# Spreading half jobs evenly over the steps of an attention pipeline

### What is the reference?

```python
def _L0_cond_ref(x, emb, src_mask, ...):
    xn = layer_norm(x, norm_w, norm_b)
    q = (xn @ q_w + q_b).reshape(Bx, Tx, H, -1)
    k = (xn @ k_w + k_b).reshape(Bx, Tx, H, -1)
    att = jnp.einsum('bnhl,bmhl->bnmh', q, k)
    att = att + (1.0 - mask) * -1000000.0
    att = jax.nn.softmax(att, axis=2)
    v = ((xn @ v_w + v_b) * src_mask[:, :, None]).reshape(Bx, Tx, H, -1)
    y = jnp.einsum('bnmh,bmhl->bnhl', att, v).reshape(Bx, Tx, Dx)
    e = jax.nn.silu(emb) @ emb_w + emb_b
    scale, shift = jnp.split(e[:, None, :], 2, axis=2)
    h = layer_norm(y, sb_norm_w, sb_norm_b) * (1.0 + scale) + shift
    h = jax.nn.silu(h) @ out_w + out_b
    return x + h
```

### What does the change do?

- `JOBS`: every step now has one half job. The fourth projection is split over step 15 of the body before and step 0; the second output product is split over steps 1 and 2 of the following body. Before, steps 0 and 15 had a full job each, and steps 1 and 2 held only x's turns.
- x's turns leave the job bank for the max bank `mx_ps[0]`, in steps 0 and 2.
- h's second turn moves from step 11 to step 10; the tanh of h moves from steps 8 and 12 to 9 and 11 (table `TANH`), and h's first product on VectorE from step 8 to step 11. The fourth projection's second part moves from step 1 to step 2.
- The embedding's four column blocks are made in steps 13 and 14 of the body of batch 0 and steps 1 and 2 of that of batch 1, and read in two halves.
- The store of the second half of the output moves to the following body, behind the rows of the fourth projection, and x is loaded for the residual after it.

```diff
--- before.py
+++ after.py
@@ -72,24 +72,27 @@
 A, Z, AZ = (0,), (1,), (0, 1)
 JOBS = {
-    0: ("proj", 3, 0, AZ), 1: ("xturn", 0, 1, AZ), 2: ("xturn", 1, 1, AZ),
+    0: ("proj", 3, 0, Z), 1: ("outp", 1, -2, A), 2: ("outp", 1, -2, Z),
     3: ("proj", 0, 1, A), 4: ("proj", 0, 1, Z), 5: ("vproj", 0, 1, A), 6: ("vproj", 0, 1, Z),
     7: ("proj", 1, 1, A), 8: ("proj", 1, 1, Z), 9: ("vproj", 1, 1, A), 10: ("vproj", 1, 1, Z),
     11: ("proj", 2, 1, A), 12: ("proj", 2, 1, Z), 13: ("outp", 0, -1, A), 14: ("outp", 0, -1, Z),
-    15: ("outp", 1, -1, AZ),
+    15: ("proj", 3, 1, A),
 }
 FIRST_JOBS = {1: ("xturn", 0, 1, AZ), 2: ("xturn", 1, 1, AZ), 3: ("proj", 0, 1, AZ), 5: ("vproj", 0, 1, AZ),
-              6: ("proj", 1, 1, AZ), 7: ("vproj", 1, 1, AZ), 8: ("proj", 2, 1, AZ)}
-SIDE = {1: ("yturn", 3, -1), 5: ("yturn", 0, 0), 7: ("hturn", 0, -1), 9: ("yturn", 1, 0),
-        11: ("hturn", 1, -1), 13: ("yturn", 2, 0)}
-LAST_JOBS = {0: ("proj", 3, 0, AZ), 9: ("outp", 0, -1, A), 10: ("outp", 0, -1, Z), 11: ("outp", 1, -1, A),
-             12: ("outp", 1, -1, Z)}
+              6: ("proj", 1, 1, AZ), 7: ("vproj", 1, 1, AZ), 8: ("proj", 2, 1, AZ), 15: ("proj", 3, 1, A)}
+SIDE = {0: ("xturn", 0, 1), 1: ("yturn", 3, -1), 2: ("xturn", 1, 1), 5: ("yturn", 0, 0), 7: ("hturn", 0, -1),
+        9: ("yturn", 1, 0), 10: ("hturn", 1, -1), 13: ("yturn", 2, 0)}
+LAST_JOBS = {0: ("proj", 3, 0, Z), 1: ("outp", 1, -2, A), 2: ("outp", 1, -2, Z), 9: ("outp", 0, -1, A),
+             10: ("outp", 0, -1, Z), 11: ("outp", 1, -1, A), 12: ("outp", 1, -1, Z)}
 LAST_SIDE = {1: ("yturn", 3, -1), 5: ("yturn", 0, 0), 6: ("hturn", 0, -1), 7: ("hturn", 1, -1),
              9: ("yturn", 1, 0), 13: ("yturn", 2, 0)}
-LAST_LATE = {(1, 2): ("proj", 3, 0), (7, 2): ("hturn", 0, -1), (8, 2): ("hturn", 1, -1)}
+LAST_LATE = {(2, 1): ("proj", 3, 0), (7, 2): ("hturn", 0, -1), (8, 2): ("hturn", 1, -1)}
+TANH = {9: 7, 11: 10}
+LAST_TANH = {7: 6, 8: 7}
 WIDE_STEP = 11
@@ -97,7 +100,7 @@
 TURN_OF = {3: 2, 0: 6, 1: 10, 2: 14}
-LATE = {(1, 2): ("proj", 3, 0), (6, 1): ("proj", 0, 1), (8, 2): ("hturn", 0, -1), (10, 1): ("proj", 1, 1),
+LATE = {(2, 1): ("proj", 3, 0), (6, 1): ("proj", 0, 1), (11, 1): ("hturn", 0, -1), (10, 1): ("proj", 1, 1),
         (12, 2): ("hturn", 1, -1), (14, 1): ("proj", 2, 1)}
 LATE_FIRST = {(11, 0): ("proj", 1, 1), (14, 1): ("proj", 2, 1)}
 X_STAT = {(10, 2): (0,), (11, 0): (1,), (11, 2): (2,), (12, 0): (3,), (13, 0): (4,)}
@@ -106,7 +109,7 @@
 TURN_STEP = 8
-EMBEDDING = {13: (0,), 14: (1, 2), 15: (3,)}
+EMBEDDING = {(0, 13): 0, (0, 14): 1, (1, 1): 2, (1, 2): 3}
 EMBEDDING_LOADS = (0, 1, 2, 3, 5, 6, 7, 9, 10)
 WARM_FIRST = {2: 5, 8: 4}
@@ -146,7 +149,7 @@
     if step < 0:
         b, step = b - 1, step + STEPS
-    return work_at(of_loop(b, SIDE, SIDE, LAST_SIDE), b, step)
+    return work_at(of_loop(b, {}, SIDE, LAST_SIDE), b, step)
 def late_at(b, step, place):
@@ -370,7 +373,7 @@
         first_ps = {("xturn", 0): job_ps[:, :], ("xturn", 1): mx_ps[0][:, 0, :], ("proj", 0): mx_ps[0][:, 1, :],
                     ("vproj", 0): mx_ps[1][:, 0, :], ("proj", 1): mx_ps[1][:, 1, :], ("vproj", 1): job_ps[:, :],
-                    ("proj", 2): st_ps[0][:, :]}
+                    ("proj", 2): st_ps[0][:, :], ("proj", 3): job_ps[:, :]}
         def job_bank(kind, i, b):
@@ -379,7 +382,7 @@
         def bank_freed(t, b):
             if isinstance(b, int) and b == -1:
-                return {7: (xt_ready, 1), 8: (mask_col_ready, 1)}.get(t)
+                return {7: (xt_ready, 1), 8: (mask_col_ready, 1), 15: (v_plain_ready, 2)}.get(t)
             if 0 not in job_at(b, t)[3]:
                 return None
             for back in range(t - 1, t - STEPS, -1):
@@ -481,6 +484,9 @@
                     pe.wait_ge(emb_loaded, EMB_DMAS * 16)
                     pe.wait_ge(*emptied("proj", 2, 1))
+                if m == KD:
+                    pe.wait_ge(*emptied("proj", 3, 1))
                 for k in range(KE):
                     mm = pe.matmul(job_ps[:, m * B:(m + 1) * B], w_e[:, k, m * P:(m + 1) * P], cond_t[:, k, :],
                                    start=(k == 0), stop=(k == KE - 1))
...
@@ -600,9 +613,9 @@
                 if freed:
                     wait(pe, *freed)
-                if isinstance(b, int) and b == 1 and t == 0:
-                    pe.wait_ge(setup_chain, 6 + 2 * KD)
+                if isinstance(b, int) and (b, t - 1) in EMBEDDING:
+                    pe.wait_ge(setup_chain, 6 + EMBEDDING[b, t - 1] + 1)
                 if kind == "proj":
                     if isinstance(d, int) and d == 0 and i == 0:
...
@@ -681,9 +696,8 @@
                     side(t, b)
                     if isinstance(b, int) and b == -1 and t == TURN_STEP:
                         turn_cond()
-                    if isinstance(b, int) and b == 0 and t in EMBEDDING:
-                        for m in EMBEDDING[t]:
-                            embedding(m)
+                    if isinstance(b, int) and (b, t) in EMBEDDING:
+                        embedding(EMBEDDING[b, t])
                     if isinstance(b, int) and b == -1 and t in WARM_FIRST:
                         keep_warm(pv_ps, WARM_FIRST[t])
...
@@ -744,21 +754,37 @@
                     act.copy(v_plain[:, 2 * i:2 * i + 2, :], ps.rearrange("p (c f) -> p c f", f=D)
                              ).then_inc(v_plain_ready, 1)
-            def read_side(b, t, half):
-                if not side_at(b, t) or side_at(b, t)[0] != "hturn":
-                    return
-                _, i, d = side_at(b, t)
-                if half == 0:
+            def read_xturn(ps, i, d):
+                act.wait_ge(turned["xturn"], KD * d + i + 1)
+                wait(act, turned["proj"], NG * d)
+                act.activation(x_norm_t[:, i, :], ps, ACT.Identity, bias=nb_col[:, i:i + 1],
+                               scale=nw_col[:, i:i + 1]).then_inc(xt_ready, 1)
+            def read_side(b, t):
+                if not side_at(b, t):
+                    return
+                kind, i, d = side_at(b, t)
+                if kind == "xturn":
+                    read_xturn(mx_ps[0][:, 0, :], i, d)
+                elif kind == "hturn":
                     act.wait_ge(turned["hturn"], KD * d + i + 1)
                     act.wait_ge(mod_ready, d + 1)
                     wait(act, h_ready, KD * d)
                     act.activation(h_lin[:, i, :], mx_ps[0][:, 0, :], ACT.Identity, bias=mod_now[:, 1, i:i + 1],
                                    scale=mod_now[:, 0, i:i + 1]).then_inc(h_lin_ready, 1)
-                else:
-                    act.wait_ge(h_lin_ready, KD * d + i + 1)
-                    act.activation(h_tanh[:, i, :], h_lin[:, i, :], ACT.Tanh).then_inc(h_tanh_ready, 1)
+            def tanh_of_h(b, t):
+                of = of_loop(b, {}, TANH, LAST_TANH)
+                if t not in of or not side_at(b, of[t]):
+                    return
+                _, i, d = side_at(b, of[t])
+                act.wait_ge(h_lin_ready, KD * d + i + 1)
+                act.activation(h_tanh[:, i, :], h_lin[:, i, :], ACT.Tanh).then_inc(h_tanh_ready, 1)
             def fill_half(i):
@@ -801,7 +827,7 @@
                     exp_unit(b, t, 0)
                     exp_unit(b, t, 1)
                     read_job(b, t - 1, 1)
-                    read_side(b, t - 1, 1)
+                    tanh_of_h(b, t)
                     if t % CH == 0:
                         yt_copy(b, t)
                     if isinstance(b, int) and b == 0 and t in EMBEDDING_LOADS:
@@ -809,7 +835,7 @@
                     exp_unit(b, t, 2)
                     exp_unit(b, t, 3)
                     read_job(b, t, 0)
-                    read_side(b, t, 0)
+                    read_side(b, t)
                 if isinstance(b, int) and b == -1:
                     place_first_max()
@@ -874,10 +900,10 @@
                 dve.wait_ge(part1_ready, 1)
                 dve.tensor_tensor(qk_parts[:, 2, :], qk_rest[:, :], qk_parts[:, 1, :], ALU.subtract).then_inc(part2_ready, 1)
-            def read_embedding():
-                dve.wait_ge(emb_ready, 2 * KD)
-                for m in range(2 * KD):
+            def read_embedding(half):
+                dve.wait_ge(emb_ready, KD * (half + 1))
+                for m in range(KD * half, KD * (half + 1)):
                     dve.tensor_scalar(emb_t[:, m, :], job_ps[:, m * B:(m + 1) * B], eb_col[:, m:m + 1],
                                       1.0 if m < KD else 0.0, ALU.add, ALU.add).then_inc(setup_chain, 1)
@@ -1075,8 +1101,8 @@
                     first_parts()
                     silu_of_cond()
                 for t in range(STEPS):
-                    if t == 0 and isinstance(b, int) and b == 1:
-                        read_embedding()
+                    if isinstance(b, int) and EMBEDDING.get((b, t - 1)) in (1, 3):
+                        read_embedding(b)
                     read_job(b, t - 1)
                     late_job(b, t, 0)
                     stats_at(b, t, 0)
```

(32 more changed lines are left out.)

### What does the profiler show before the change?

One profiled execution on the slowest core, in us unless ns is written; L12 is line 12 of the kernel. 1 busy time (PEld: TensorE's weight loads), 2 busy tenths in 40 slices (PEclk: granted clock), 3 DMA queues, 4 the chain that ended last, 5 costly groups with the idle time before them and its releaser, 6 DMA issues.

```text
span 531.7 us, 10099 instructions
## 1 busy us (share of the span) xinstructions
PE 510.8 (96%) x2851; PEld 190.9 (36%) x2851; DVE 414.4 (78%) x661; ACT 351.0 (66%) x645; POOL 225.4 (42%) x270
## 2 busy tenths in 40 slices
PE   8899999999999999999999999999999999988987
PEld 3423333433343333433343333333334333422334
DVE  6796778787887878787897879787887877877525
ACT  2316776677767777677767777677766777666761
POOL 4384223654353534544445444445436444234011
PEclk9999999999999999999999999999999999999999
DMA  5345353423325343342325343342335333251011
GB/s 153 121 126 182 86 162 98 139 82 104 120 78 162 88 135 101 124 137 79 120 82 163 95 139 90 103 149 79 120 89 169 99 94 90 89 156 37 20 60 40
DMA packets 55098, 57.95 MB, mean 109 GB/s; under 512 B 12424, under 2 KB 42248, under 8 KB 55072
## 3 DMA queue, kind: packets, MB, share of 16 engines
q1 hardware_dynamic: 52464, 55.40, 34.6%
q10 hardware_dynamic: 2608, 2.24, 1.5%
HBM read 36.35 MB, written 21.00 MB: 108 GB/s over the span
## 4 chain that ended last, share of the span: by engine, by line
PE 76%; ACT 9%; issue 6%; DVE 4%; POOL 3%; DMA 1%; ACTq 0%; SPq 0%; POOLq 0%; DVEq 0%
PE pv_ps L571 21%; PE st_ps L555 19%; PE mx_ps L519 11%; PE job_ps L612 7%; ACT probs L711 6%; PE job_ps L634 5%; PE job_ps L621 5%; PE mx_ps L659 3%; DVE negmax L906 2%; PE mx_ps L532 2%; ACT h_tanh L761 1%; PE mx_ps L664 1%; DMA k_rows<-qk_dram 1%; PE job_ps L485 1%; DMA x_in<-in_x 1%
## 5 line engine op out<-in xcount | busy, mean ns | idle before, releaser
L906 DVE TENSOR_REDUCE negmax<-mx_ps 128x2 f32<-128x1024 f32 x256 | 303.1, 1220 | 87.2 <-PE mx_ps L519 86.3
L711 ACT ACTIVATE probs<-st_ps 128x512 f32<-128x512 f32 x502 | 273.4, 600 | 125.6 <-PE st_ps L555 125.3
L555 PE MATMUL st_ps<-q_rows,k_rows 115*128 115x512 bf16 x502 | 157.4, 383 | 5.3 <-ACT probs L711 2.3
L571 PE MATMUL pv_ps<-probs,v_rows 128*32 128x512 f32 x1024 | 136.4, 605 | 0.6 <-ACT probs L711 0.6
L519 PE MATMUL mx_ps<-k_rows,q_rows 51*128 51x512 bf16 x512 | 79.6, 382 | 1.9 <-DMA k_rows<-qk_dram 1.9
L1184 POOL TENSOR_TENSOR qk_parts<-qk_rest,qk_parts 128x512 bf16<-128x512 f32 x31 | 36.0, 1162 | 103.9 <-DVE qk_parts L980 103.9
L555 PEld LDWEIGHTS st_ps<-q_rows,k_rows 115*128 115x128 bf16 x502 | 38.8, 97 | 107.6 <-ACT probs L711 76.1
L1169 POOL TENSOR_TENSOR qk_parts<-qk_full,zero 128x512 bf16<-128x512 f32 x29 | 32.0, 1103 | 96.6 <-ACT qk_full L733 96.6
L612 PE MATMUL job_ps<-x_norm_t,w_qk 128*128 128x512 f32 x116 | 58.0, 592 | 0.0
L519 PEld LDWEIGHTS mx_ps<-k_rows,q_rows 51*128 51x128 bf16 x512 | 15.8, 94 | 110.9 <-issue 54.4
L1175 POOL TENSOR_TENSOR qk_rest<-qk_full,qk_parts 128x512 f32<-128x512 f32 x31 | 35.9, 1158 | 4.2 <-ACT qk_parts L725 2.0
(11 more groups left out here) (116 smaller groups left out, 402.8 us busy)
## 6 DMA issues: line engine op xcount, KB each, us to landing
qk_dram<-qk_parts SPq DMA_DIRECT2D x128, 128.0 KB
q_rows<-qk_dram SPq DMA_DIRECT2D x124, 96.0 KB, 2.6
k_rows<-qk_dram SPq DMA_DIRECT2D x124, 96.0 KB, 2.6
x_in<-in_x SPq DMA_DIRECT2D x16, 256.0 KB, 2.9
x_res<-in_x SPq DMA_DIRECT2D x8, 512.0 KB, 4.3
out<-out_sb SPq DMA_DIRECT2D x16, 256.0 KB, 2.7
k_rows<-mask_dram SPq DMA_DIRECT2D x64, 6.0 KB
w_e<-in_L_cond_emb_w ACTq DMA_DIRECT2D x4, 256.0 KB, 3.1
```

The source lines that it names most:

```text
L555: pe.matmul(st_bank(b, t, h), k_rows[0:ROWS_ALL, g, h, c * P:(c + 1) * P], q_rows[0:ROWS_ALL, g, h, :], start=True, stop=True).then_inc(st ...
L571: mm = pe.matmul(pv_ps[VW * h:VW * (h + 1), :], v_rows[:, c, g * GH + h, :], probs[:, t % P_SLOTS, h, :], start=(c == 0), stop=(c == CH - ...
L711: act.activation(probs[:, t % P_SLOTS, h, :], st_bank(b, t, h), ACT.Exp).then_inc(exp_done, 1)
L906: dve.tensor_reduce(by_pair[:, :, j, c], mx_ps[j][:, :, :], AXIS_X, ALU.max, negate=True).then_inc(max_done, 1)
```

### What were the times without the change?

| item | value |
|---|---|
| median of three timed runs | 533.97 us |
| the profiled execution | 533.38 us, span 531.7 us |
| TensorE matmuls | 510.8 us busy, 96% of the span |
| VectorE / ScalarE / GpSimd busy | 414.4 / 351.0 / 225.4 us |
| granted TensorE clock | 0.999 of full |
| maxima of a pair of heads (L906) | 1220 ns each, two a step |
| exponential of one head (L711) | 600 ns each, four a step |
| turn of the maxima (L532) | 277 ns on TensorE |
| step with half a job and a turn into the max bank | 305.86 to 309.66 us: 3.80 us, 0.38 over one without the turn |
| ScalarE read of a projection (L733) / of x's turn (L738) | 704 ns / 0.78 us |
| ScalarE tanh of h (L761) / copy of y (L797) | 0.64 / 0.59 us |
| VectorE output read (L968) / second part (L980) | 0.68 / 0.42 us |
| VectorE idle ahead of the maxima of step 3 (292.97 us) | 0.54 us |

### What was predicted before the run?

TensorE was taken to bound the kernel; 0.9 us of 1.8 us of waits a batch returns, about 6 us in seven batches, taken as 5.2: 534.0 - 5.2 = 528.8 us, range 525.3 to 533.0.

### What happened to the run time?

Run time stayed within half a per cent, down by 0.43%.

The changed kernel takes 531.46 us (median of 5, 530.54 to 531.81) against 533.97 us before (533.20 to 534.20): a ratio of 0.9957, with a 95% interval of 0.9944 to 0.9969. It is faster by 2.5 us, a little under half of the forecast 5.2 us.

A forecast was written before the change was run, and what follows sets the result against it.

The forecast's parts named there:

- first term: TensorE, one batch: floor of 58.9 us with half a job in all 16 steps, against 60.66 now, so 1.8 lost to waits.
- four waits: TensorE: 0.37 us too much twice where tanh meets y's copy; x-turn steps take 4.07 for 3.60 and 3.56 for 2.94.
- The costs taken off: Per batch: 0.3 us for step 0's ScalarE reads, 0.4 for step 10's and tanh, 0.2 for VectorE in steps 2 to 4.
- 0.9 us of the 1.8 returns, in seven batches: TensorE: of the 1.8 us a batch lost to waits, 0.9 is regained, about 6 us over seven batches.
- Equal batches: Whole loop: the saving of 0.9 us in one batch was taken for seven batches, about 6 us.
- the ends: Ends of the program: they hold less than the batches, so 5.2 us was taken as the total saving.

### Why was the prediction right in direction and wrong in size?

**Direction and first term: right.** The forecast said that TensorE is the limit, that 16 steps with half a job each have a floor of 58.9 us a batch, and that the kernel before lost 1.8 us a batch above it to four waits. Each of the named waits went: the steps with x's turns lost 0.47 and 0.62 us and run at exactly their work now (4.07 and 3.81 us), and the two steps in which tanh met the copy of y on ScalarE fell from 3.79 to 3.42 us. With h's schedule left as it was, the other parts of the change gave 0.95 us a batch (60.66 to 59.71).

**The costs taken off: none of them appeared.** The forecast charged 0.3 us for two ScalarE reads in step 0, 0.4 for step 10 with the tanh behind it, and 0.2 for VectorE in steps 2 to 4. Measured, the three together are under 0.1 us: from step 0 to 1 pass 3.83 us against 3.80 of work, from step 10 to 11 3.81 against 3.80 and to step 12 3.42, and the steps from 1 to 5 take 4.07, 3.81, 3.42 and 3.42 us, which is their work.

**The failed step: "0.9 us of the 1.8 returns, in seven batches".** In batches 2 to 5, 1.6 of the 1.8 us was lost again in one place for which the forecast had no term, VectorE in steps 11 to 13, and only 0.12 us a batch stayed (60.66 to 60.54). The change moves h's first product on VectorE from step 8 to step 11, into the steps where x's statistics stand already. It fills the 0.79 us that VectorE had idle there, while TensorE needs 0.8 us less for the same three steps (10.92 us of work, where 11.72 passed before), half of it through the removed waits and half because h's second turn left step 11. VectorE then has no idle moment from step 11 to step 13, the maxima of step 13 begin late, and the turn of y on TensorE waits: from step 13 to 14 pass 5.68 us against 4.08 of work. This is the main cause of the small gain. Moving only x's statistics, with the load of x (2.0 us with the moments, when nothing holds them up: 0.74, 0.74 and 0.56), out of these steps to steps 7 to 9 brought the 5.68 back to 4.08 us and the kernel to 528.3 us with h untouched; moving only the product to step 9 brought it to 4.50 us and 529.7 us; putting all of h's schedule back brought it to 4.15 us and 529.5 us. The kernel before took 533.7 to 533.9 us beside these runs.

**A second cost inside it: VectorE and GpSimd block each other.** h's second product, which reads two operands in SBUF, took 1.51 us in these batches instead of 0.68, since GpSimd's bf16 part of the projection had begun 0.08 us ahead of it. Two shifts bring this on. Without the tanh in step 12, ScalarE begins to read the projection 3.04 us after that step's P·V group began, where it was 3.26; and the fuller VectorE begins the product 3.97 us after it instead of 3.73. So the product comes after GpSimd's operation instead of before. With GpSimd made to wait until the product was done, and nothing else changed, the product took 0.68 us, the stretch from step 13 to 14 5.10 us, and the kernel 528.8 us. So about 0.6 of the 1.6 us hangs on the overlap. The Trainium skill, "SBUF — State Buffer", section "SBUF: two separate sides", says that the port pair which VectorE and GpSimd share is an exclusive lock, which also a VectorE operation with two SBUF inputs takes against a GpSimd operation that reads SBUF, and that whoever starts first holds it for the whole instruction. The traces agree for this pair of operations in every batch but one: GpSimd first, the product takes 1.51 and GpSimd 1.04 us; the product first (by 0.16 us, with x's statistics moved), 0.68 and 1.42. In batch 1 the recorded starts are 0.02 us apart, GpSimd's first, and yet it was GpSimd's operation that lengthened, to 1.60 us.

**Equal batches: wrong.** The forecast multiplied one batch by seven. Batch 6 has no x statistics and gained 2.04 us, all that was to be had (0.38 of it is the turn of x that step 0 of the last body does not have); batches 2 to 5 gained 0.5 us together; batch 0 gained 0.8; batch 1 lost 0.3. Batch 1 carries the embedding's columns in steps 1 and 2, behind turns that wait for the maxima with no job before them to cover it: 4.69 and 4.65 us instead of 4.07 and 3.81. With the columns ahead of the turns the two steps were 4.07 and 3.85 us, but the batch gained just 0.4 us of this 1.4, since h's product then fell behind GpSimd's operation and its step 13 grew by 1.0 us. The forecast said of the ends only that they hold less; batch 1 alone lost 0.3 us, more than two of the four middle batches saved (0.12 us each).

**What stays open.** How the 1.6 us divides is not a fixed sum: the costs of the moved product, the statistics and the overlap with GpSimd depend on each other, and taking away one moves the others (1.2 us for the product's place, 0.6 for the overlap, 1.6 for the statistics). That the queue on VectorE holds all of it is shown; a share for each is not. Nor is it shown what makes the first P·V group begin at 42.4 us in one profiled execution and at 44.5 in another.

### What carries over to other kernels?

Where TensorE is full, evening out its steps shows the next engine's busiest stretch: add up that engine's work between the two waits that tie it to TensorE, in the stretch where operations are being moved to, and not its mean share (VectorE was at 78%, and had no idle time in three steps). Count that engine's time as well as its work: a wait taken away from TensorE is taken away from the other engine's time too. Steps that look alike in a steady loop can differ in one operation, so read the first and last batches apart before multiplying. And when an operation with two SBUF operands on VectorE stands near one on GpSimd, check which will begin first after the change; moving an unrelated load of work to an idle stretch can be worth more than the change itself: with x's statistics moved, the batches together fell by another 3.9 us, where the change alone had brought 3.1.

### What did the runs show of the hardware?

- h's product on VectorE took 0.68 or 0.69 us in all 16 cases before, and up to 1.51 us after, with the same operands and the same place behind two maxima. The lengthening, 0.83 us, is close to the 0.96 us that GpSimd's operation still had to run. Starts that lie tens of nanoseconds apart in the records do not tell which of the two is held up: with starts at 147.49 (GpSimd) and 147.51 us (VectorE), GpSimd took 1.60 us and VectorE 0.68; with 147.27 and 147.31, GpSimd took 1.04 and VectorE 1.55.
- A VectorE operation on only 128x4 elements (the negated mean of x) took 0.17 us with its neighbours on GpSimd out of the way, 0.59 and 0.71 us beside them, and 0.97 us with GpSimd's operation shifted onto it; in the three longer cases it ended 0.03 us after GpSimd's operation. Another of that size (the variance of x plus a constant) took 1.13 us instead of 0.16 when it began 0.08 us behind GpSimd's. The Trainium skill, "SBUF — State Buffer", section "Who interferes with whom", lists `tensor_scalar` among the VectorE operations that can enter a mode that uses the shared pair and so contend with GpSimd; the durations fit that.
- Two ScalarE reads of 0.69 and 0.77 us right after each other in step 0, ahead of the next step's exponentials, cost TensorE nothing that can be seen (from step 0 to 1 pass 3.83 us against 3.80 of work, and the next stretch is 4.07). That the two banks of scores cover a delay of this size is likely; no run here takes them away.
